# Fewer and shorter warming matmuls, and a new order of calls on four engines, in an eight-core hybrid block

### What does this kernel compute?

```python
x = x + attention(layernorm(x))   # s = x W_spin + b; softmax((s W_J) s^T / 16) s; tanh(beta * (s + gi + field))
x = x + ffn(layernorm(x))         # fp4_linear(silu(fp4_linear(x, w_gate)) * fp4_linear(x, w_up), w_down)
x = x + scan(layernorm(x))        # delta = mean(softplus(x W_delta + b)); h = dA * h + delta * (x B); y = h C + D x
x = x + ffn(layernorm(x))

def fp4_linear(x, w):
    return einsum('bsk,nk->bsn', fp4_quant_dequant(x), fp4_quant_dequant(w))
```

### Which lines change?

The kernel before makes seven warming matmuls of 512 columns; the new one makes three of 512 columns and two of 256. The wait for the input's arrival goes with one of those taken out. The order of calls is new on TensorE, VectorE, ScalarE and GpSimd through the whole kernel; the functions themselves stay as they are, except for the switch of ScalarE's tables (`tables(TANH_SILU)`), which is now also called by hand ahead of `w_copy(0)`. The diff is cut to the beginning of each engine's list and to the place of `w_T(7)`; the rest is of the same kind, neighbouring calls that change places by a few positions.

```diff
-    WARM_UP = 4
+    WARM_UP = 3
...
             tables(EXP_LN)
             a_norm(0)
+            a_lnT(0)
             a_norm(2)
-            a_lnT(0)
+            s_expA()
             a_lnT(1)
...
             a_aggr(2)
-            a_aggr(3)
             a_bias(0)
             a_norm(1)
+            a_aggr(3)
+            a_norm(3)
             a_bias(1)
-            a_norm(3)
...
-            def stay_warm():
-                nc.tensor.matmul(G[0], ident[:], ident[:, 0:1].to_broadcast([P, BANK]), start=True, stop=True)
+            def stay_warm(columns):
+                nc.tensor.matmul(G[0][:, 0:columns], ident[:], ident[:, 0:1].to_broadcast([P, columns]), start=True, stop=True)
 
             pe.wait_ge(ident_done, 1)
             for _ in range(WARM_UP):
-                stay_warm()
-            pe.wait_ge(x_loaded[0], 16)
-            stay_warm()
+                stay_warm(BANK)
             pe.wait_ge(normA["mv_done"], 2)
-            stay_warm()
+            stay_warm(BANK // 2)
             pe.wait_ge(normA["rstd_done"], 1)
-            stay_warm()
+            stay_warm(BANK // 2)
 
 
             a_lnT(0)
+            a_sT(0)
             a_lnT(1)
-            a_sT(0)
             a_sT(1)
             a_sT(2)
             a_sT(3)
             a_stok(0)
-            a_gi()
             a_eT(0)
             a_eT(1)
+            a_gi()
             a_score(0)
...
             x_T(0)
-            w_T(7)
             f_gu(0)
...
             f_gu(5)
+            w_T(7)
+            f_gu(6)
```

More of the change, by code:

```diff
@@ L379, in _ @@
             w_q(1)
+            a_sg()
             w_q(2)
-            a_sg()
             w_q(3)
@@ L394, in _ @@
             x_q(2)
+            x_q(3)
             f_y(0)
             f_y(1)
-            x_q(3)
-            f_q(0)
             f_y(2)
             f_y(3)
+            f_q(0)
             f_q(1)
@@ L403, in _ @@
             f_y(4)
+            f_q(3)
             f_y(5)
-            f_q(3)
             f_q(4)
+            s_veps(0)
+            f_q(5)
+            s_rstd(0)
             f_y(6)
-            s_veps(0)
-            s_rstd(0)
-            f_q(5)
             f_y(7)
             f_q(6)
-            f_q(7)
             s_veps(1)
             s_rstd(1)
+            f_q(7)
             s_skip(0)
             s_skip(1)
+            s_veps(2)
             s_skip_add(0)
             s_skip_add(1)
-            s_veps(2)
             s_rstd(2)
@@ L423, in _ @@
             x_rstd(4)
-            s_skip(2)
             s_veps(3)
             s_rstd(3)
+            s_skip(2)
             x_q(4)
@@ L439, in _ @@
             f_y(8)
-            f_y(9)
             x_q(7)
             f_q(8)
-            f_q(9)
+            f_y(9)
             f_y(10)
             f_y(11)
+            f_q(9)
             f_q(10)
@@ L638, in _ @@
             a_sT(1)
-            w_code(0)
             a_eT(0)
             a_eT(1)
+            w_code(0)
             w_code(1)
+            a_gi()
             w_code(2)
-            s_expA()
-            a_gi()
             a_exp(0)
-            a_exp(1)
             a_stok(0)
             a_stok(1)
+            a_exp(1)
             a_probT(0)
+            w_code(3)
             a_exp(2)
             a_probT(1)
-            w_code(3)
             a_exp(3)
+            tables(TANH_SILU)
             w_copy(0)
@@ L661, in _ @@
             w_copy(3)
+            x_norm(0)
             a_probT(3)
-            x_norm(0)
             x_norm(1)
-            a_tanh(2)
             x_code(0)
             w_copy(4)
+            a_tanh(2)
             w_copy(5)
             w_copy(6)
+            x_T(0)
             x_code(1)
-            x_T(0)
+            w_code(4)
             a_tanh(3)
-            f_silu(0)
             x_T(1)
             x_norm(2)
-            w_code(4)
-            w_copy(7)
+            f_silu(0)
+            f_silu(1)
             x_norm(3)
-            f_silu(1)
             x_code(2)
@@ L682, in _ @@
             f_silu(3)
+            x_T(2)
+            x_code(3)
             f_silu(4)
-            x_T(2)
+            f_silu(5)
+            w_copy(7)
             f_code(0)
-            x_code(3)
-            f_silu(5)
             f_code(1)
-            w_copy(8)
+            x_T(3)
             f_silu(6)
             f_silu(7)
-            x_T(3)
             f_silu(8)
-            w_copy(9)
+            w_copy(8)
             f_code(2)
@@ L697, in _ @@
             f_hT(0)
+            f_hT(1)
+            w_copy(9)
             f_silu(9)
-            f_hT(1)
             f_silu(10)
+            f_hT(2)
             f_code(4)
+            f_code(5)
             f_silu(11)
-            f_hT(2)
+            f_hT(3)
             tables(EXP_LN)
-            f_code(5)
-            f_hT(3)
             f_hT(4)
-            f_code(6)
             s_lnT(0)
             f_hT(5)
+            f_code(6)
             f_code(7)
@@ L714, in _ @@
             s_zrelu(0)
+            s_zrelu(1)
             s_exp(0)
-            s_zrelu(1)
             s_log(0)
@@ L723, in _ @@
             s_zabs(3)
+            s_zrelu(2)
             s_exp(1)
+            s_zrelu(3)
             s_log(1)
-            s_zrelu(2)
-            s_zrelu(3)
             s_lnT(2)
             s_dA(1)
-            s_zrelu(4)
+            x_code(4)
             s_zabs(4)
             s_zabs(5)
-            x_code(4)
+            s_zrelu(4)
             s_zrelu(5)
             s_exp(2)
+            s_log(2)
             s_lnT(3)
             x_T(4)
-            s_log(2)
             s_zabs(6)
+            s_zabs(7)
+            s_exp(3)
+            s_dA(2)
+            s_log(3)
             s_zrelu(6)
-            s_zabs(7)
-            s_dA(2)
-            s_exp(3)
             s_zrelu(7)
-            s_log(3)
             x_code(5)
@@ L755, in _ @@
             f_silu(16)
+            f_code(8)
+            x_code(7)
             f_silu(17)
-            f_code(8)
+            f_silu(18)
+            f_silu(19)
+            x_T(7)
+            f_silu(20)
             f_code(9)
[L759 to L763, removed]
             f_code(10)
@@ L767, in _ @@
             f_silu(21)
+            f_silu(22)
             f_hT(9)
-            f_silu(22)
+            f_silu(23)
             f_code(12)
-            f_silu(23)
+            f_code(13)
             f_hT(10)
-            f_code(13)
+            f_hT(11)
             f_code(14)
-            f_hT(11)
             f_hT(12)
@@ L1035, in _ @@
             a_aggr(2)
-            a_aggr(3)
             a_bias(0)
             a_norm(1)
+            a_aggr(3)
+            a_norm(3)
             a_bias(1)
-            a_norm(3)
             w_max(0)
+            w_s1(0)
             w_max(1)
-            w_s1(0)
             w_inv(0)
+            w_s1(1)
             w_max(2)
-            w_s1(1)
+            w_y(0)
             w_s1(2)
             w_inv(1)
+            w_y(1)
             w_inv(2)
-            w_y(0)
-            w_y(1)
             w_y(2)
+            w_shift(0)
             w_max(3)
-            w_shift(0)
+            a_nmax(0)
             w_s1(3)
-            a_nmax(0)
-            w_max(4)
             w_shift(1)
@@ L1060, in _ @@
             a_nmax(1)
+            w_inv(3)
+            w_y(3)
             a_rinv(0)
+            a_nmax(2)
+            w_max(4)
+            a_nmax(3)
+            w_s1(4)
             a_rinv(1)
[L1063 to L1067, removed]
+            a_rinv(2)
             w_inv(4)
-            w_y(4)
+            a_rinv(3)
             a_mix(0)
             w_shift(3)
+            w_y(4)
             w_lo(0)
             w_lo(1)
-            a_rinv(2)
             a_mix(1)
             a_add(0)
-            a_rinv(3)
             x_stats(0)
@@ L1086, in _ @@
             x_max(0)
+            x_s1(0)
             x_bias(1)
-            x_s1(0)
+            x_inv(0)
             a_mix(2)
-            x_inv(0)
+            x_y(0)
             x_max(1)
-            x_y(0)
             x_s1(1)
+            x_shift(0)
+            x_inv(1)
+            w_lo(4)
+            x_y(1)
             a_add(2)
[L1095 to L1098, removed]
             w_lo(5)
-            w_lo(6)
             x_lo(0)
+            x_shift(1)
             a_mix(3)
-            x_shift(1)
             x_stats(2)
             x_aggr(2)
+            w_shift(4)
             a_add(3)
@@ L1109, in _ @@
             x_bias(2)
+            x_lo(1)
+            w_lo(6)
+            x_max(2)
             f_h(0)
-            x_lo(1)
-            x_max(2)
+            f_h(1)
+            x_s1(2)
             x_bias(3)
-            x_s1(2)
             x_inv(2)
-            w_shift(4)
             x_y(2)
-            f_h(1)
-            f_h(2)
             x_max(3)
             x_shift(2)
+            x_s1(3)
+            s_negA()
+            f_h(2)
+            x_inv(3)
+            f_h(3)
+            x_y(3)
             f_max(0)
@@ L1124, in _ @@
             f_max(2)
+            x_lo(2)
```

(133 more changed lines are left out.)

### What did one profiled run look like?

How to read it: one execution, slowest core, us unless ns; L and a number is a source line. 1 busy time by engine, 2 the same in 40 slices (tenths; PEclk the granted TensorE clock), 3 DMA queues, 4 the chain that set the end, 5 groups by cost and what they waited for, 6 DMA issues and landing times.

```text
span 121.3 us, 1987 instructions; the slowest of 8 cores (119.9 to 121.3 us)
## 1 busy us (share of the span) xinstructions
PE 111.2 (92%) x596; PEld 85.3 (70%) x596; DVE 94.2 (78%) x279; ACT 68.9 (57%) x159; POOL 58.6 (48%) x94
## 2 busy tenths in 40 slices
PE   4999979999679969999999999977999999999991
PEld 2345858456569838798899787864676778889970
DVE  0624699479979999899998858796979999996521
ACT  4032145867589667556778355556879663754410
POOL 3320000669243236657795786437062569897100
PEclk9999999999999999999999999999999999999998
DMA  3899930000000000000000000000000000001111
GB/s 119 186 278 303 314 126 0 0 5 0 0 3 3 0 0 0 0 0 0 8 0 0 0 0 5 3 0 0 0 0 0 5 0 3 0 0 46 43 46 46
DMA packets 2315, 4.67 MB, mean 39 GB/s; under 512 B 256, under 2 KB 768, under 8 KB 2304
## 3 DMA queue, kind: packets, MB, share of 16 engines
q1 hardware_dynamic: 2304, 4.54, 12.3%
HBM read 4.02 MB, written 0.52 MB: 37 GB/s over the span
## 4 chain that ended last, share of the span: by engine, by line
PE 75%; DVE 10%; ACT 6%; issue 5%; POOL 1%; POOLq 0%; ACTq 0%
PE gu_ps L1440 23%; PE dn_ps L1472 16%; PE gu_ps L1526 8%; PE side_ps L1321 6%; PE h_ps L1456 4%; PE side_ps L1364 4%; DVE wst L850 2%; PE h_ps L1321 2%; PE side_ps L1422 2%; PE dn_ps L1384 2%; PE side_ps L1507 1%; ACT sT L495 1%; PE side_ps L1486 1%; PE side_ps L1516 1%; DVE nmax L869 1%
## 5 line engine op out<-in xcount | busy, mean ns | idle before, releaser
L314 POOL TENSOR_TENSOR wst<-wk,wscale 128x1024 f32<-128x1024 bf16 (+2 forms) x5 | 8.2, 1654 | 20.7 <-DVE wk L812 20.7
L1440 PE MATMUL gu_ps<-wgu_hi,xT_hi 128*128 128x512 f32 (+1 forms) x48 | 15.6, 406 | 0.1
L348 POOL TENSOR_TENSOR hq<-hk,hs 128x512 f32<-128x512 bf16 (+1 forms) x16 | 12.6, 791 | 5.9 <-DVE hk L812 5.9
L1472 PE MATMUL dn_ps<-wd_hi,hT_hi 128*128 128x256 f32 (+1 forms) x48 | 14.9, 310 | 0.2 <-DVE X L992 0.2
L1440 PE MATMUL gu_ps<-wgu_hi,xT_lo 128*128 128x512 f32 (+1 forms) x48 | 14.1, 376 | 0.0
L1440 PE MATMUL gu_ps<-wgu_lo,xT_hi 128*128 128x512 f32 (+1 forms) x48 | 14.1, 375 | 0.0
L322 POOL TENSOR_TENSOR h<-h,hinv 128x512 f32<-128x512 f32 (+1 forms) x16 | 12.7, 809 | 2.7 <-DVE hinv L982 2.6
L1472 PE MATMUL dn_ps<-wd_lo,hT_hi 128*128 128x256 f32 (+1 forms) x48 | 13.4, 279 | 0.0
L1472 PE MATMUL dn_ps<-wd_hi,hT_lo 128*128 128x256 f32 (+1 forms) x48 | 13.4, 278 | 0.0
L570 ACT ACTIVATE silu<-gu_ps 128x256 f32<-128x256 f32 (+1 forms) x24 | 8.7, 363 | 6.4 <-PE gu_ps L1440 6.3
L337 POOL TENSOR_TENSOR xq<-xk,xs 128x256 f32<-128x256 bf16 x8 | 5.2, 649 | 14.3 <-DVE xk L812 14.3
(11 more groups left out here) (124 smaller groups left out, 265.7 us busy)
## 6 DMA issues: line engine op xcount, KB each, us to landing
wst<-in_w_gate_up_dram SPq DMA_DIRECT2D x2, 512.0 KB, 8.7
wst<-in_w_down_dram SPq DMA_DIRECT2D x2, 352.0 KB, 10.1
X<-in_x_dram SPq DMA_DIRECT2D x2, 256.0 KB, 3.3
out_dram<-X SPq DMA_DIRECT2D x4, 128.0 KB, 1.9
wst<-in_w_gate_up_dram SPq DMA_DIRECT2D x1, 384.0 KB, 10.2
params<-in_small_dram SPq DMA_DIRECT2D x1, 275.0 KB, 6.4
wspT<-in_w_spin_t_dram SPq DMA_DIRECT2D x1, 256.0 KB, 5.5
wjT<-in_w_j_t_dram SPq DMA_DIRECT2D x1, 256.0 KB, 8.4
```

Of the source, the lines that this page charges most:

```text
L314: nc.gpsimd.tensor_tensor(blocks(wst[k][:, 0:n]), blocks(wk[k][:, 0:n].bitcast(BF16)), per_block(wscale[:, k, 0:nb], nb), ALU.mult).then_i ...
L348: nc.gpsimd.tensor_tensor(blocks(hq[:, s, at]), blocks(hk[:, s, at].bitcast(BF16)), per_block(hs1[:, s, b0:b1], b1 - b0), ALU.mult).then_i ...
L1440: last = nc.tensor.matmul(gu_ps[:, to], left[:, n % DEPTH, c], right[:, c, to], start=(k == 0 and c == 0), stop=(k == 2 and c == C - 1))
L1472: last = nc.tensor.matmul(DN[:, 0:D], left[0:rows, n % DEPTH, c], right[0:rows, c], start=(c == 0 and k == 0), stop=(c == FC - 1 and k == 2))
```

### What were the times without the change?

| what | value |
|---|---|
| time, median of three runs | 123.16 us |
| the profiled execution: its own time, and its span on the slowest core (core 7) | 123.08 us, 121.3 us |
| TensorE busy, VectorE busy | 111.2 us (92%), 94.2 us (78%) |
| warming matmuls, share of the chain that ended last | 7.7% |
| first ScalarE copy of the transposes (`lnT`), in the chain | begins at 11.33 us, 0.61 us |
| first feed-forward matmuls (`f_gu`), in the chain | begin at 44.62 us |
| granted TensorE clock, mean of core 7 | 0.996 |

### What was expected?

It took TensorE's warming until 10.86 us and a nearly full VectorE from about 15 to 45 us as the bounds, with TensorE packed behind. 123.16 - 1.8 gave about 121.4 us, range 120.6 to 122.9 us.

### Did it help?

New time over old: 0.9733, so faster.

The kernel after takes 119.95 us (median of four runs, 119.36 to 120.53), against 123.11 us (123.06 to 123.24) before. The ratio is 0.9733, with a 95% interval of 0.9687 to 0.9779: 3.2 us less. In two of the four runs after, one core had its clock fall late in the kernel, and they took 120.41 and 120.53 us; the two in which no core did took 119.36 and 119.50 us.

What follows compares the result with a forecast made beforehand.

Steps and rivals of the forecast that it cites:

- The warming: Kernel's start: two whole warming matmuls out and two halved, so the transposes begin about 2.6 us earlier.
- What is given back at once: First projection, now ahead of the second transposes, waits for ScalarE's 0.61 us copy: about 0.5 us lost, 2.1 us left.
- The step that failed: Attention up to the feed-forward stage: VectorE pulls its share into about 3.6 us of idle time; stage starts 1.8 us earlier.
- Behind it: From the feed-forward stage on, TensorE is packed; the new order may win or lose a few tenths, put at zero.
- The way to a slower end: Clock falls at the first copy, 8 to 16 us at half speed, VectorE waits added: about 124.5 us; slower 0.09.

### Why was the prediction wrong?

The prediction was 121.4 us, in a range of 120.6 to 122.9 us; the kernel took 119.95 us. The direction was right, the gain (3.2 us) was nearly twice the forecast (1.8 us). The main cause of the measured outcome is that two gains add up, and that the new order keeps the short warming from costing the clock: the attention begins 2.1 us earlier (its scores at 19.29 instead of 21.38 us on core 7), and the stretch from the scores to the feed-forward block is 1.8 us shorter (21.34 instead of 23.16 us). Behind it 0.4 us is lost, and this core's span is 3.5 us shorter.

- **The warming.** Forecast: the transposes begin 2.6 us earlier. Measured: 2.63 us (10.70 to 8.07 us).
- **What is given back at once.** Forecast: about 0.5 us, as the first projection waits for ScalarE's copy. Measured: 10.68 to 11.22 us from the transposes to the scores, 0.54 us, with a wait of 0.69 us for that copy.
- **The step that failed: from the scores to the feed-forward block.** The prediction let VectorE's fixed work on the weights eat 0.3 of the 2.1 us that the earlier transposes leave, and gave the new order of calls no gain of its own there; it expected the feed-forward block 1.8 us earlier. It came 44.54 - 40.63 = 3.9 us earlier on core 7. This stretch was set by the order in which VectorE took up its work more than by the amount. TensorE waited 1.80 us for a mix of the attention's output that stood in VectorE's queue behind two rounding steps of the down weights; after the change, with one of them moved ahead of the last two maxima of the scores and the other behind the mix, it waited 0.41 us. With the short warming and the old order the stretch took 23.2 to 23.3 us on every core, however early the scores came; with the new order and the old warming 20.8 us on seven cores of eight; with the short warming and only VectorE's new order 21.8 us. So VectorE's order is worth 1.4 us of the 2.4 us. With the order of the other engines up to the first feed-forward matmul it was 21.4 us on three cores. The last 0.6 us lie right at that matmul, by the rows: a VectorE step on the down weights (0.68 us) that moved behind the one the matmul waits for, and a transpose of down weights that moved behind the matmul. The trace of before had the wait of 1.80 us as TensorE's longest, and the change moved just the calls ahead of it.
- **Behind it.** Forecast: zero. Measured: 0.4 us more on a core whose clock stays up (76.76 to 77.17 us).
- **The way to a slower end.** Named, with 124.5 us: less warming and a pause at the first copy let the clock fall from 8 to 16 us. That didn't come: behind the pause of 0.69 us the granted clock stayed at 1.00 up to 70 us on all eight cores. But the short warming alone does cost the clock, at two other places. With the short warming alone the kernel took 125.43 us, 1.6% more than before. That has two causes. With the old order TensorE reaches the products with the weight `wglT` before its load has landed, waits up to 1.6 us, and on two of eight cores the clock falls to 1.2 GHz behind that wait. And on seven of eight cores the clock falls again at about 82 us, after the pauses of the scan stage, for 1.5 us. Moving only these products behind the next ones took away the first (123.72 us); two idle matmuls in the pauses took away the second (121.65 us). The full change has the same move against the first. Against the second it has shorter pauses, 0.45, 0.18 and 0.33 us in place of 0.66 and 0.51 us, and one core of eight fell. TensorE's rows of the kernel after, core 4, the one that fell all the same:

```profile
77.42 0.69 PE L1522 MATMUL side_ps<-params,hs 16*128 16x256 f32 x2 [0.45 <-DVE hs L1023]
78.29 0.41 PE L1487 MATMUL side_ps<-ident,sn 128*128 128x128 f32 x2 [0.18 <-ACT zrelu L611]
79.03 0.51 PE L1423 MATMUL side_ps<-ident,xq 128*128 128x128 f32 x2 [0.33 <-POOL xq L337]
```

The early half of the clock's behaviour agrees with what the Trainium skill, "TensorE: Matmul & The Clock Gate", Part 1, states, that "the default state is throttled, and activity releases the throttle": passes of the same warming matmul start 0.85 us apart at first and 0.43 us apart from 8.11 us on (core 7 of the kernel before). The granted clock in the profile's rows reads 1.00 over both, so this first rise is seen from the spacing alone.

One of VectorE's two rounding steps took 3.04 us in the kernel before, from 28.68 us on; the same operation on the same size took 0.89 us at 32.69 us, with GpSimd idle. This agrees with the Trainium skill, "SBUF — State Buffer", "SBUF: two separate sides", which says that VectorE and GpSimd share a pair of ports as an exclusive lock: of a GpSimd instruction that reads SBUF and a VectorE instruction with two SBUF inputs, the one that starts first has the pair for its whole instruction, and the other is blocked. A sum on GpSimd ran from 28.59 to 30.97 us, and 30.97 + 0.89 us is within 0.2 us of the long row's end. No run took that sum away, but one core shows the step without it: on core 2 of the kernel with the short warming and the products with `wglT` moved, the step began as the sum ended, at 28.07 us, and took 0.88 us. It gained nothing by that, as the scale row ahead of it took 2.39 us instead of 0.17 us. So the new order is not shown to have removed these blocked times: the step took 1.57 us after the change, and a scale row 1.53 us.

What stays open: the kernel before has pauses as long as the one with the short warming alone (in both TensorE was busy for 1.70 of 3 us in the worst stretch seen), and yet the clock fell there on one core of eight and not on seven. That the pause is needed for the fall is shown by filling it; why the same pause is mostly harmless with the longer warming isn't, and so its length alone doesn't decide. That the shorter pauses of the new order are what keeps the clock up in the full change is the likely reading: the same short warming and early order, with the old later order, fell on five cores of eight. When the pauses come changed too, and neither was tried on its own. Nor was a kernel tried with all three, the short warming, the new order and the filled pauses.

### What carries over to other kernels?

When a stage ahead of a busy engine's queue is shortened, look at what its successors will now meet: here a load landed too late for the earlier work, and the wait cost the clock as well as the time. A wait of the busiest engine on another engine's result is a matter of the other's order before it is one of its load: see what stands directly ahead of the result in that queue, and who needs it when. Give warming matmuls to pauses behind which the clock is seen to fall, rather than to the start alone, and judge the clock on all cores, as the slowest sets the time.

### What was not expected of the hardware?

- With the short warming alone, pauses of 0.66 and 0.51 us, with short matmuls between them, were followed by a fall of the granted clock from 1.00 to about 0.5 for some 3 us on seven of eight cores; two matmuls of 256 columns (0.60 and 0.70 us in the rows) prevented it on all eight, and made the kernel 2.1 us faster (123.72 to 121.65 us).
- The clock's first rise is not at the same time on all cores. In the kernel before the transposes began between 9.05 and 10.70 us behind the same fourteen passes, and this difference is carried to the end: the cores' spans of 119.9 to 121.3 us follow it, but for the one on which the clock fell. The Trainium skill, "TensorE: Matmul & The Clock Gate", Part 1, says that the moment varies from run to run, as the monitor runs freely; the spread over the cores agrees.
- In the kernel with the short warming and the new order up to the first feed-forward matmul, cores 6 and 7 had a granted clock of 0.81 from 24 to 36 us, which no other profiled execution showed. TensorE's matmuls `stok,probT` took 2.28 us there, instead of 1.89 us. The stretches of core 7:

```profile
18.00:21.00 3.00, 3.00 (x9) 1.41 (x8) 2.96 (x5) 2.89 (x5) 0.20 (x1) 1.00 0.00 0
...
24.00:30.00 6.00, 6.00 (x19) 3.49 (x18) 5.45 (x12) 4.21 (x10) 5.67 (x3) 0.81 0.01 3
30.00:36.00 6.00, 6.00 (x37) 5.43 (x36) 5.08 (x14) 4.25 (x8) 2.36 (x3) 0.81 0.00 1
```
